# Shared expert inside the cross attention, two halves behind

**Profiler page.** The page is one execution under the profiler, slowest core; times in us unless marked ns, Lnnn a source line. Parts: engine busy times, 40 slices in busy tenths (PEclk is TensorE's granted clock), DMA queues, the critical chain, the costliest instruction groups (busy, mean ns, idle before and its releaser), DMA issues.

```text
span 1010.6 us, 29093 instructions
## 1 busy us (share of the span) xinstructions
PE 847.5 (84%) x11108; PEld 597.7 (59%) x11108; DVE 661.5 (65%) x1584; ACT 436.8 (43%) x775; POOL 320.5 (32%) x338
## 2 busy tenths in 40 slices
PE   2999989999999999998995757585489999999992
PEld 1645445555555555555564646464379878988881
DVE  6658767777777777777733665655676656766671
ACT  0332245555555555555562313132244355555561
POOL 5110001111111111111113225665860026767766
PEclk9999999999999999999997755565599999999997
DMA  5599421313131313130004113243482166667652
GB/s 164 173 213 194 160 75 35 79 35 80 35 79 36 79 36 79 35 79 4 3 4 122 53 52 111 81 157 106 158 263 56 53 184 101 108 118 116 113 84 24
DMA packets 98821, 94.45 MB, mean 93 GB/s; under 512 B 13539, under 2 KB 88240, under 8 KB 98560
## 3 DMA queue, kind: packets, MB, share of 16 engines
q1 hardware_dynamic: 82048, 75.23, 27.7%
q0 software_dynamic: 16640, 17.36, 9.9%
HBM read 46.93 MB, written 38.65 MB: 85 GB/s over the span
## 4 chain that ended last, share of the span: by engine, by line
PE 48%; DVE 22%; DMA 12%; issue 8%; POOL 5%; SPq 2%; ACT 1%; POOLq 1%; ACTq 0%; DVEq 0%
DVE mx L796 10%; PE banks L1367 10%; PE banks L1317 5%; PE banks L1293 5%; PE banks L1575 4%; DMA y<-xn,blk_rows 3%; PE banks L1282 2%; POOL y L545 2%; PE banks L1318 2%; PE banks L1588 2%; PE banks L1503 2%; PE banks L1478 2%; PE banks L1313 2%; PE banks L1340 2%; PE banks L1518 2%
## 5 line engine op out<-in xcount | busy, mean ns | idle before, releaser
L796 DVE TENSOR_REDUCE mx<-banks 128x1 f32<-128x320 f32 (+2 forms) x576 | 279.4, 523 | 105.9 <-PE banks L1318 65.5
L1146 ACT ACTIVATE probs<-banks 128x640 f32<-128x640 f32 (+1 forms) x288 | 207.9, 776 | 179.8 <-PE banks L1348 158.8
L1575 PE MATMUL banks<-xT,w_hi 128*128 128x256 f16 x896 | 157.4, 274 | 6.6 <-DVE xT L1023 3.0
L1367 PE MATMUL banks<-probs,v 128*32 128x128 f32 (+2 forms) x3840 | 129.7, 270 | 0.6 <-issue 0.3
L1575 PE MATMUL banks<-xT,w_lo 128*128 128x256 f16 x448 | 122.8, 274 | 0.0
L1367 PEld LDWEIGHTS banks<-probs,v 128*32 128x32 f32 x3840 | 90.0, 109 | 27.5 <-issue 4.9
L1575 PEld LDWEIGHTS banks<-xT,w_hi 128*128 (+1 forms) x896 | 88.1, 98 | 19.5 <-issue 8.2
L1317 PE MATMUL banks<-k_stack,q_stack 128*64 128x128 f16 x768 | 86.9, 238 | 12.1 <-issue 2.4
L433 POOL TENSOR_TENSOR x_rows<-x_rows,att 128x256 f32<-128x256 f32 x32 | 23.0, 722 | 227.1 <-DVE att L839 227.1
L1318 PE MATMUL banks<-k_stack,q_stack 128*64 128x192 f16 (+1 forms) x768 | 86.9, 244 | 0.9 <-issue 0.9
L1588 PE MATMUL banks<-w_hi,xT 128*128 (+1 forms) x448 | 82.7, 273 | 4.2 <-ACT xT L1237 2.1
(11 more groups left out here) (186 smaller groups left out, 1545.5 us busy)
## 6 DMA issues: line engine op xcount, KB each, us to landing
w_raw<-in_w_all SPq DMA_DIRECT2D x9, 768.0 KB, 6.1
blk_rows<-slots SPq DMA_DIRECT2D x20, 265.0 KB, 3.0
w_raw<-slots SPq DMA_DIRECT2D x20, 265.0 KB, 3.1
k_stack<-qk_parts SPq DMA_DIRECT2D x72, 64.0 KB, 2.2
q_stack<-qk_parts SPq DMA_DIRECT2D x72, 64.0 KB, 2.3
v_rows<-v_out SPq DMA_DIRECT2D x16, 272.0 KB, 4.7
v<-v_rows SPq DMA_DIRECT2D x8, 544.0 KB, 4.7
v<-v_rows SPq DMA_DIRECT2D x16, 272.0 KB, 5.9
```

Of the source, the lines that this page charges most:

```text
L796: nc.vector.tensor_reduce(mx[:, pair, col:col + 1], WORK[r][:, 0:width], AX.X, ALU.max).then_inc(work_used[r], 1)
L1146: nc.scalar.activation(probs[q % 3][:, 2 * p:2 * p + 2, 0:width], ST[p][:, :, 0:width], ACT.Exp, scale=SCALE).then_inc(exped[p], 1)
L1367: last = nc.tensor.matmul(PO[32 * k:32 * k + 32, bank, at:at + tokens.stop - tokens.start], V[hf][:, which, key_tile, h * VW:h * VW + 32], ...
L1575: last = nc.tensor.matmul(ps[:, base + r, GROUP * m:GROUP * m + GROUP], w[:, e, which, c, P * m:P * m + P], (x_lo if lo else x_hi)[r][:, c ...
```

**Old kernel.**

| what | before |
|---|---|
| median of three runs | 1011.65 us |
| profiled execution, its time | 1012.32 us |
| its span | 1010.6 us |
| PE, DVE, ACT, POOL busy | 847.5, 661.5, 436.8, 320.5 us |
| VectorE, 512 columns from PSUM (L1023), mean | 691 ns |
| ScalarE, 512 columns from PSUM (L1216), mean | 585 ns |

**Computes.**

```python
x = x + attn(layernorm(x))                  # block-sparse self-attention, x is [4, 1024, 256]
x = x + cross_attn(layernorm(x), ctx, ctx)  # one head of 256, 77 keys in each batch
x = x + ffn(layernorm(x))

def ffn(x):                                 # xt: 4096 tokens; 8 experts, 2 taken for each token
    scores = softmax(xt @ gate_w.T)
    top_vals, top_idx = top_k(scores, 2)
    y = sum over experts of combine[:, e] * ((silu(xt @ w1[e] + b1[e]) * (xt @ w3[e] + b3[e])) @ w2[e] + b2[e])
    z = (silu(xt @ sw1 + sb1) * (xt @ sw3 + sb3)) @ sw2 + sb2       # the shared expert: every token
    return y + z
```

**Modification.** The sixteen shared blocks go. The shared expert works on halves of 512 tokens inside the steps of the cross attention instead, two halves behind: step n does the shared expert of half n - 2, on the transposed, normed rows that the gate also reads. Its two upper matrices' products (24 of 512 columns) stand together behind the scores of step n; the lower matrix's (24 of 256 columns) stand at the end of the step. The accumulators share PSUM banks 4 and 5 with the values, and have 6 and 7 to themselves; both turns of rows now use banks 1 and 2. The shared weights are the first to be read. Halves 6 and 7 of it come behind the last step, halves 0 to 5 in steps 2 to 7. X is stored batch by batch, and the routed blocks begin when all rows are dispatched. Logits and routing tables are kept for one batch at a time.

```diff
-SHARED_BLOCKS = BATCH * TOKENS // GROUP
+LAG = 2
+HALVES = 2 * BATCH
+SHARED_AT = [EXPERTS] + list(range(EXPERTS))
...
+        sx_hi, sx_lo, sh_hi, sh_lo = (sb(name, [P, CHUNKS, HALF * P], f16) for name in ("sx_hi", "sx_lo", "sh_hi", "sh_lo"))
+        s_h = sb("s_h", [P, CHUNKS, HALF * P])
+        y_more = s_h[:].rearrange("p c (a d) -> p (c a) d", d=DIM)
...
+            def store_base(b):
+                sp.wait_ge(sy_kept, 2 * b + 2)
+                for src, dst in x_parts(out, b, X[:, b * TILES:(b + 1) * TILES, :]):
+                    sp.dma_start(dst, src).then_inc(base_out, 16)
+
+            for n in range(HALVES):
+                keep_rows(n, n % 2)
+                if n < EXPERTS - 1:
+                    sp.wait_ge(low_made, n + 1)
+                    load_weights(n + 2, n % 2)
+                if n >= LAG + 2 and n % 2 == 0:
+                    store_base((n - LAG) // 2 - 1)
...
             sp.wait_ge(ordered, 1)
+            sp.wait_ge(low_made, EXPERTS + 1)
             for k in range(BUFS):
-                sp.wait_ge(x_turned, SHARED_BLOCKS - BUFS + k + 1)
...
+            def shared_h(m):
+                dve.wait_ge(s_sil, m + 1)
+                dve.wait_ge(sb_made, m + 1)
+                for c in range(CHUNKS):
+                    last = nc.vector.scalar_tensor_tensor(out=s_h[:, c, :], in0=ps[:, 6 + c, :], scalar=b3_sb[:, EXPERTS, c:c + 1],
+                                                          in1=s_h[:, c, :], op0=ALU.add, op1=ALU.mult)
+                last.then_inc(sh_made, 1)
+
+            def shared_h_low(m):
+                dve.wait_ge(sh_hi_made, m + 1)
+                nc.vector.tensor_tensor(sh_lo[:], s_h[:], sh_hi[:], ALU.subtract).then_inc(sh_lo_made, 1)
+
+            def shared_x_low(m):
+                dve.wait_ge(sx_hi_made, m + 1)
+                nc.vector.tensor_tensor(sx_lo[:], xT3[:], sx_hi[:], ALU.subtract).then_inc(sx_lo_made, 1)
+
+            def shared_y(m):
+                dve.wait_ge(sy_made, m + 1)
+                dve.wait_ge(shared_bias_in_x, m + 1)
+                tiles = X[:, HALF * m:HALF * m + HALF, :]
+                for j in range(2):
+                    last = nc.vector.scalar_tensor_tensor(out=tiles[:, 2 * j:2 * j + 2, :], in0=ps[:, 6 + j, :].rearrange("p (t d) -> p t d", t=2), scalar=W_SCALE ** -2,
+                                                          in1=tiles[:, 2 * j:2 * j + 2, :], op0=ALU.mult, op1=ALU.add)
+                last.then_inc(sy_kept, 1)
...
             def step(b, s, inner=False):
                 n = halves_at(b, s)
                 last = not inner and s == 1
-                if inner or last:
-                    low_part(n - 1, 1 - s)
+                m = n - LAG
                 dve.wait_ge(cs_made, n + 1)
                 nc.vector.tensor_reduce(neg_max[:], ps[:, 0, 0:HALF * KEYS].rearrange("p (t k) -> p t k", k=KEYS), AX.X, ALU.max,
                                         negate=True).then_inc(neg_ready, 1)
                 if n >= 3 and n % 2 == 1:
                     route_ranks(n // 2 - 1)
+                if n >= 1:
+                    norm3(n - 1, b - (1 - s), 1 - s)
                 if not last:
                     tile_moments(n + 1, stats, stat2, var2, mv2)
-                if inner or last:
-                    norm3(n - 1, b - (1 - s), 1 - s)
+                if n == 0:
+                    dve.wait_ge(ff_bias_in, 48)
+                    nc.vector.tensor_scalar(b3_sb[:], b3_sb[:], W_SCALE, None, ALU.mult)
+                if m >= 0:
+                    shared_h(m)
                 if not last:
                     norm(n + 1, mv2, rs2, rstd2, xn2, [(turned2, n + 1)], xn2_ready)
                 dve.wait_ge(cp_ready, n + 1)
...
                 lastx.then_inc(x2_ready, 1)
-                if inner or last:
-                    keep_logits(n - 1)
+                if m >= 0:
+                    shared_h_low(m)
                 wait_apart(dve, x2_ready, n + 1)
                 tile_moments(n, stats3, stat3, var3, mv3)
+                if n >= 1:
+                    keep_logits(n - 1)
+                    shared_x_low(n - 1)
                 if n >= 2 and n % 2 == 0:
                     route_logits(n // 2 - 1)
+                if n < HALVES:
+                    low_part(n, n % 2)
+                if m >= 0:
+                    shared_y(m)
...
             each_half(dve, step)
-            norm3(2 * BATCH - 1, BATCH - 1, 1)
-            low_part(EXPERTS - 1, 1)
-            keep_logits(2 * BATCH - 1)
+            norm3(HALVES - 1, BATCH - 1, 1)
+            shared_h(HALVES - 2)
+            keep_logits(HALVES - 1)
+            shared_h_low(HALVES - 2)
+            shared_x_low(HALVES - 1)
             route_logits(BATCH - 1)
-            dve.wait_ge(ff_bias_in, 48)
-            nc.vector.tensor_scalar(b3_sb[:], b3_sb[:], W_SCALE, None, ALU.mult)
-            low_part(EXPERTS, 0)
             route_ranks(BATCH - 1)
-            split_x(Block(0, 0), 0)
+            shared_y(HALVES - 2)
 
             link(nc.vector.tensor_tensor(tot_f[:], next_at[0:1, :], cap_f[0:1, :], ALU.subtract))
...
+            shared_h(HALVES - 1)
+            shared_h_low(HALVES - 1)
+            low_part(EXPERTS, 0)
+            shared_y(HALVES - 1)
...
                 nc.scalar.copy(cpT[:], ps[:, 3, :]).then_inc(cpT_copied, 1)
+                if n - LAG >= 0:
+                    shared_sil(n - LAG)
                 if not first:
-                    copy_xT(n - 1, 1 - s, turned3, 6, xT3, [], xT3_copied)
+                    copy_xT(n - 1, 1 - s, turned3, 1, xT3, [(sx_lo_made, n - 1)] if n > 1 else [], xT3_copied)
                 if not last:
 
                     copy_xT(n + 1, 1 - s, turned2, 1, xT2[1 - s], [], xT2_copied)
+                if n - LAG >= 0:
+                    shared_h_high(n - LAG)
+                if not first:
+                    shared_x_high(n - 1)
                 split_weights(n, s, b + 1)
                 if n >= 2 and n % 2 == 0:
                     gate_exp(n // 2 - 1)
 
+            def shared_sil(m):
+                if m == 0:
+                    act.wait_ge(ff_bias_in, 48)
+                act.wait_ge(sa_made, m + 1)
+                need(act, sh_lo_made, m)
+                for c in range(CHUNKS):
+                    last = nc.scalar.activation(s_h[:, c, :], ps[:, 4 + c, :], ACT.Silu, bias=b1_sb[:, EXPERTS, c:c + 1], scale=1.0 / W_SCALE)
+                last.then_inc(s_sil, 1)
+
+            def shared_h_high(m):
+                act.wait_ge(sh_made, m + 1)
+                need(act, sy_made, m)
+                nc.scalar.copy(sh_hi[:], s_h[:]).then_inc(sh_hi_made, 1)
+
+            def shared_x_high(m):
+                act.wait_ge(xT3_copied, m + 1)
+                need(act, sb_made, m)
+                nc.scalar.copy(sx_hi[:], xT3[:]).then_inc(sx_hi_made, 1)
...
-            copy_xT(2 * BATCH - 1, 1, turned3, 6, xT3, [], xT3_copied)
+            shared_sil(HALVES - 2)
+            copy_xT(HALVES - 1, 1, turned3, 1, xT3, [(sx_lo_made, HALVES - 1)], xT3_copied)
+            shared_h_high(HALVES - 2)
+            shared_x_high(HALVES - 1)
             gate_exp(BATCH - 1)
             split_weights(EXPERTS, 0, EXPERTS // 2 + 1)
-            act.wait_ge(ff_bias_in, 48)
-
-            def high_x(t, first):
-                n = first + t.n
+            shared_sil(HALVES - 1)
+            shared_h_high(HALVES - 1)
...
                 last.then_inc(cs_made, 1)
+                if n - LAG >= 0:
+                    shared_up(n - LAG, 0)
+                    shared_up(n - LAG, 1)
                 if first:
                     pe.wait_ge(pads, 2)
                 pe.wait_ge(cp_ready, n + 1)
@@ -1512,58 +1562,95 @@
                     last = nc.tensor.transpose(ps[:, 3, P * t:P * t + P], cp[:, t, :], ident[:])
                 last.then_inc(cp_turned, 1)
                 if not first:
-                    turn(n - 1, xn3[1 - s], 6, xn3_ready, xT3_copied, turned3)
+                    pe.wait_ge(xT2_copied, n + 1)
+                    turn(n - 1, xn3[1 - s], 1, xn3_ready, xT3_copied, turned3)
+                if n - LAG >= 0:
+                    pe.wait_ge(s_sil, n - LAG + 1)
                 pe.wait_ge(cpT_copied, n + 1)
                 for t in range(HALF):
                     last = nc.tensor.matmul(ps[:, 4 + t // 2, 256 * (t % 2):256 * (t % 2) + 256], cpT[:, P * t:P * t + P], Vc[:, b, :], start=True, stop=True)
                 last.then_inc(cv_made, 1)
+                if not first:
+                    pe.wait_ge(xT3_copied, n)
                 if not last_:
                     turn(n + 1, xn2, 1, xn2_ready, xT2_copied, turned2)
                 if not first:
                     gates(n - 1)
+                if n - LAG >= 0:
+                    shared_down(n - LAG)
                 if n >= 2 and n % 2 == 0:
                     rank(n // 2 - 1)
 
+            PARTS = ((w_hi, 0), (w_lo, 0), (w_hi, 1))
+
+            def shared_up(m, which):
```

(144 more changed lines are left out.)

56 lines of the change are left out of this document (28 added, 28 removed).

**Effect.** Faster: a run takes 1.5% less time than it did.

The changed kernel took 996.8 us, the median of four runs (994.42 to 1002.14), against 1012.09 us before in the same comparison: ratio 0.9851, 95% interval 0.9803 to 0.9900. It is faster by some 15 us. Its profiled execution took 995.61 us, its span 993.9 us.

A forecast was written before the change was run, and what follows sets the result against it. Where the change acts, no engine was taken as full: a chain from the scores over VectorE, ScalarE and back sets the length. 1011.6 - 51 + 34 = 994.6 us; predicted 994 us, range 972 to 1018.

The forecast's parts named there:

- 51 us won at most: Sixteen shared blocks, about 69 us, removed; routed blocks begin at 756 at the earliest instead of about 807.
- 34 given back: Cross attention lengthened by the shared expert's work: 30 us over three pairs of halves and about 4 us in the tail.
- The dispatch that is no longer hidden: After the last choice at 724.2: 3 us of ranks, sixteen scatters at 1.49 us, load, turn, split; routed blocks from 756.
- The steps: Cross-attention pairs of halves: 54 us estimated, 10 more each; three pairs carry shared work, 30 us.
- The tail: Behind the last cross-attention half, with the upper products around the last turn: about 4 us more.
- The clock: Cross attention: products behind the scores raise it; if it stays at half, about 1050 us (chance of slower 0.20).
- The routed blocks: Last stage, beginning at about 807 before and 756 at the earliest after; no change of their length was in the sum.

**Why the prediction was right, and where its terms were off.**

The main cause: the stage of the sixteen shared blocks, 69 us long, was gone from the end of the chain, but only 47.2 us of it could be kept, because GpSimd's scatters of the last batch's rows, which it had hidden, now stand open. And 34.7 us went back into the cross attention, whose chain the shared expert's work lengthens: from the third half's row maxima to the last slot numbers it took 183.3 us and not 148.6. With the shared expert left out altogether this stretch took 148.0 us and the kernel 956.77 us, 40 us less than the changed kernel (32.7 less in the profiled spans) and about 55 less than before: that is the price of the shared expert inside the cross attention, and the ceiling of the move.

- **The forecast time and direction.** 994 us, in a range of 972 to 1018, was forecast, and 996.8 measured. The forecast said 51 us won at most; the stretch from the last slot numbers to the first routed product fell from 79.16 to 31.91 us, 47.2 us. Of the net 17 us forecast (51 won, 34 given back), these stretches show 12.5 (47.2 and 34.7). The other 4.1 us of the span's 16.7 fell in stretches that were taken as unchanged, so it is partly luck that the total came out so near.
- **The dispatch that is no longer hidden.** The forecast had GpSimd's last sixteen scatters hold the routed blocks back, and they do: they were issued from 763.54 to 785.54 us on the chain. With eight of the sixteen left out, the wait from the last slot numbers to the first routed product fell from 31.9 to 23.6 us. Without any shared products ahead, it was 34.05 us, so the last halves' products don't hold the routed blocks. The blank rows that SyncE writes behind each expert's last row come next: they had landed 7.7 us before the last scatter, and with eight scatters left out only 0.2 us before it. The term was too small by 2.6 us: from the last choice to the first routed product the forecast had 31.8 us (724.2 to 756) and the trace 34.4 (759.12 to 793.47). The landing of the last scatter, 2.49 us from the start of its issue, wasn't in the sum; and the first of the sixteen began 4.4 us behind the choice and not 3, as GpSimd was still at the scatters of the batch before.
- **The steps.** Ten us more for a pair of halves, 30 us in all, were forecast. The two whole pairs took 55.8 and 55.1 us against 44.4, and with the first step with shared work (33.0 against 27.5) the sum is 27.5 us. The total held, but partly by luck: the ten was an estimate and not a sum of its parts, and no table load of ScalarE was counted. The SiLU and the exponential take turns, and eleven loads of 1.28 us fall between 578 and 735 us, the six ahead of the SiLU on the chain, 7.7 us. With the exponential in place of SiLU the steps and the tail got 12.4 us shorter by the trace, though the time fell only from 996.8 to 990.73 us, with overlapping intervals. Beyond the loads' own 7.7 us, the products ran faster: from the fourth half's maxima to the fifth's, the mean granted clock was 0.89 without the loads and 0.74 with them.
- **What in a step costs.** With one of every three products of the shared expert the kernel took 974.82 us, and the steps and tail were 21.4 us shorter; TensorE's products are the largest part if they are taken away first. With the table loads gone as well it took 971.37 us, and 9.7 us of the lengthening stayed, in the remaining product, the splits and the handoffs. The shares depend on which is removed first: the loads were worth 12.4 us with all products and 4.2 with one of three, though six of them stand on the chain in both. The clock is one thing that ties them together: as the loads went, it rose in the first case (0.80 to 0.82 over the stretch) and fell in the second (0.70 to 0.67). A finer division stays open.
- **The tail.** 4 us more were forecast for the stretch behind the last half's maxima; up to the last slot numbers it took 7.2 more. VectorE's order is a part of that. The timeline of the changed kernel shows it:

```profile
749.62 0.19 DVE L988 COPY logits<-banks 128x32 f32<-128x32 f32 x1 [0.19 <-PE banks L1532]
750.53 2.83 DVE L923 TENSOR_TENSOR sh_lo<-s_h,sh_hi 128x1024 f16<-128x1024 f32 x1 [0.72 <-ACT sh_hi L1239]
753.29 1.21 DVE L927 TENSOR_TENSOR sx_lo<-xT,sx_hi 128x1024 f16<-128x1024 f32 x1
754.42 0.21 DVE L1013 TENSOR_REDUCE t<-logits 128x8 f32<-128x64 f32 x1
```

The last logits are copied at 749.62, but their routing (L1013) begins only at 754.42, behind two splits of the shared expert. Yet the scatters did not wait for it. GpSimd issues its 64 scatters in the order of the rows, and the last batch's sixteen begin with the 49th. In the changed kernel the first line here is the start of its train, the second the 48th scatter, the third the 49th:

```profile
738.87 1.10 POOL L455 TENSOR_SCALAR var_eps<-mv 128x4 f32<-128x4 f32 x1 [9.05 <-DVE mv L818]
...
762.26 0.97 POOL L515 DMA_INDIRECT slots<-rows,slot  x1 [0.30 <-DVE slot L1046]
763.54 0.97 POOL L515 DMA_INDIRECT slots<-rows,slot  x1 [0.30 <-issue]
```

From 738.87 to 785.54 GpSimd never paused for more than 0.31 us. The last slot numbers came at 761.96, while it was still at the batch before; the profile puts the 48th down to them, but its pause of 0.30 us is the one ahead of nearly every scatter. So routing ahead of the splits would win nothing here by itself; it wasn't tried. What GpSimd had waited for are the last half's moments (mv), 16.8 us behind the maxima and 11.9 before (707.48). From the maxima to the first of the sixteen scatters it was 41.4 us and 35.9 before (731.49): 5.6 us more on the path that counts, against the 4 forecast.

- **The clock.** The forecast made it the question: near half in the steps before, it would rise with the products right behind the scores, or the kernel would take 1050 us. It rose: from 0.59 to 0.79 as a mean from 578 to 740 us, and it was 0.58 there without the shared expert. In a step the rise shows in the distance of the upper products of 512 columns, from the timeline of the changed kernel:

```profile
610.99 0.63 PE L1599 MATMUL banks<-sx_hi,w_hi 128*128 128x512 f16 x1
611.42 0.63 PE L1599 MATMUL banks<-sx_hi,w_lo 128*128 128x512 f16 x1
...
614.78 0.38 PE L1599 MATMUL banks<-sx_hi,w_hi 128*128 128x512 f16 x1
615.00 0.38 PE L1599 MATMUL banks<-sx_hi,w_lo 128*128 128x512 f16 x1
```

They follow at 0.43 us first and at 0.22 from 614.78 on, the two levels of 1.2 and 2.4 GHz; TensorE had been without a pause since the scores. The Trainium skill ("TensorE: Matmul & The Clock Gate", What's actually happening) says that the throttled clock is the default and that activity releases it; the trace agrees, 0.43 to 0.22 us without a pause. The faster clock also paid for old work: the scores of that step's successor took 1.94 us, while with one product of three they took 3.63 at the same place. Only every second step gained so: the scores of the others still took 3.63 us, against 3.64 before.

- **The routed blocks.** They were taken as unchanged; first to last product took 181.6 us against 184.7, 3 us less. That is no more than traces with the same routed code differ by: with the exponential in place of SiLU it was 185.3 us. Before, twelve stores of X stood between 805.78 and 821.5 us, and the first scatter of outputs began at 823.72; now it begins at 807.98, 14.5 us behind the first routed product and not 16.7. The chain of waits of before runs through those stores to that scatter; that the earlier stores are worth these 2 us is argued from this, and wasn't tried.

**What to carry to other kernels.**

Work that is moved off the end wins only down to what it had been hiding: look for the next engine that is still busy under it (here GpSimd, with sixteen scatters), and count what it still has ahead of that work and the landing of its last transfer. Idle time of TensorE in a stage with a chain isn't free room: work put into it lengthened the chain by 34.7 us, and the functions that come with the products (here a second table of ScalarE) are counted by their place in each engine's order and not by their busy time. Work that lies ahead of another engine's wait, as the splits ahead of the routing do, costs only if that engine is free by then.

**What the runs showed of the hardware.**

A change of ScalarE's table cost its load and next to nothing beside it. In the timeline of the changed kernel, copy, load and SiLU:

```profile
618.66 0.59 ACT L1211 COPY cpT<-banks 128x512 f32<-128x512 f32 x1 [5.57 <-PE banks L1562]
619.26 1.28 ACT L1233 ACT_TABLE_LOAD   x1
620.56 1.27 ACT L1233 ACTIVATE s_h<-banks,b_sb 128x512 f32<-128x512 f32 x2
```

The load begins 0.01 us behind the copy and the SiLU 0.02 us behind the load. The Trainium skill ("ScalarE: Activation LUTs", What ACT_TABLE_LOAD costs) states 1283 ns for the load, which agrees, and 1380 ns more for a drain, which this trace doesn't show; the measurement decides, and a switch here is 1.3 us.

The last scatter of the last batch took 2.49 us to land behind sixteen scatters and 5.41 us behind eight; I had taken the landing as fixed. While it was under way, the DMA engines were busy 0.34 of the time in the first case and 0.70 in the second, where eight writes of blank rows landed only 0.2 us before it. That these slowed it is argued from this, and wasn't tried.
